# Longer rows for the W2 tiles and two spacers in SBUF, in a graph block of split-precision matmuls

## What was changed

The W2 tiles get rows of 384 elements (1536 bytes) instead of 258 (1032 bytes); the matmuls still read 258 of them. An unused tile of 64 bytes per partition is placed behind them, and one of 416 bytes in front of the zt tiles. Nothing else differs: the same instructions in the same order, on other addresses.

```diff
     W2N = D + 2
+    W2ROW = D + P
...
-        w2_hi, w2_lo = sb("w2_hi", [P, HC, W2N], F32R), sb("w2_lo", [P, HC, W2N], F32R)
+
+        w2_hi, w2_lo = sb("w2_hi", [P, HC, W2ROW], F32R), sb("w2_lo", [P, HC, W2ROW], F32R)
+        sb("spacer_x", [P, 16])
...
         x1 = sb("x1", [P, 2, GR, D])
+        sb("spacer_z", [P, 104])
         zt_hi, zt_lo = sb("zt_hi", [P, DC, GN], F32R), sb("zt_lo", [P, DC, GN], F32R)
...
-                                       (w2_hi[:, hc, :], w2_lo[:, hc, :]), hc == 0, hc == HC - 1)
+                                       (w2_hi[:, hc, 0:W2N], w2_lo[:, hc, 0:W2N]), hc == 0, hc == HC - 1)
```

## The program it belongs to

```python
# x [64,128,256], adj [64,128,128]
x = layernorm(x + softmax(inv_scale * mask * sum(q * (adj @ (k*mask)))) * (x @ Wv))
def hypergraph_conv(x, adj, W, b):          # H = (adj != 0)
    return Dn * (H @ (Be * (H.T @ (x @ W.T)))) + b
h = relu(hypergraph_conv(x, adj, W1, b1))   # 256 -> 512
h = layer_norm(h, gamma, beta)
y = hypergraph_conv(h, adj, W2, b2)         # 512 -> 256
x = layernorm(x + (y + x))
```

## Where the time went without the edit

| what | before |
|---|---|
| time, median of 3 runs | 409.8 us (409.39 to 409.85) |
| profiled execution | 409.26 us, its span 407.5 us |
| granted TensorE clock, mean | 0.996 |
| PE busy | 394.4 us, 97% of the span, 2704 matmuls |
| PE weight loads busy | 357.5 us, 88% |
| VectorE / ScalarE / GpSimd busy | 336.3 us (83%) / 283.5 us (70%) / 216.9 us (53%) |
| h W2 matmuls (three groups of 256) | 289, 285, 282 ns mean of one |
| W1 z matmuls (three groups of 128) | 419, 396, 395 ns mean of one |

### Its profile

The page is one execution under the profiler, slowest core; times in us unless marked ns, Lnnn a source line. Parts: engine busy times, 40 slices in busy tenths (PEclk is TensorE's granted clock), DMA queues, the critical chain, the costliest instruction groups (busy, mean ns, idle before and its releaser), DMA issues. The chain is left out here.

```text
span 407.5 us, 8053 instructions
## 1 busy us (share of the span) xinstructions
PE 394.4 (97%) x2704; PEld 357.5 (88%) x2704; DVE 336.3 (83%) x1098; ACT 283.5 (70%) x499; POOL 216.9 (53%) x200
## 2 busy tenths in 40 slices
PE   8899999999999999999999999999999999999893
PEld 7788989999898999989899998989999898999681
DVE  3576888897988889798988979798897979887875
ACT  3458576867859586785958678595868859585672
POOL 1563566565546656554665655556565555644122
PEclk9999999999999999999999999999999999999998
DMA  8821507151241615134161513415160341411102
GB/s 253 306 78 27 180 3 207 54 159 48 84 176 54 206 54 166 41 103 158 54 206 55 165 43 92 168 54 206 54 194 13 116 144 54 154 54 27 52 1 104
DMA packets 19489, 44.50 MB, mean 109 GB/s; under 512 B 4340, under 2 KB 4468, under 8 KB 19444
## 3 DMA queue, kind: packets, MB, share of 16 engines
q1 hardware_dynamic: 19160, 43.20, 32.1%
q10 hardware_dynamic: 288, 0.79, 0.6%
HBM read 35.56 MB, written 8.42 MB: 108 GB/s over the span
## 5 line engine op out<-in xcount | busy, mean ns | idle before, releaser
L266 PE MATMUL ps<-w_hi,h_lo 128*128 128x258 f32 x256 | 73.9, 289 | 0.0
L266 PE MATMUL ps<-w_hi,h_hi 128*128 128x258 f32 x256 | 73.0, 285 | 0.0
L266 PE MATMUL ps<-w_lo,h_hi 128*128 128x258 f32 x256 | 72.2, 282 | 0.0
L979 POOL TENSOR_TENSOR q<-sq 128x512 f32<-128x512 f32 x31 | 42.3, 1365 | 42.1 <-ACT sq L514 42.1
L266 PE MATMUL ps<-zt_hi,w_lo 128*128 128x512 f32 x128 | 53.6, 419 | 0.0
L507 ACT ACTIVATE h<-ps,vec_cols 128x512 f32<-128x512 f32 x64 | 43.8, 685 | 13.4 <-PE ps L266 11.8
L968 POOL TENSOR_TENSOR u_lo<-u,u_hi 128x512 fp32r<-128x512 f32 x28 | 36.2, 1291 | 29.8 <-ACT u_hi L521 25.4
L266 PE MATMUL ps<-zt_hi,w_hi 128*128 128x512 f32 x128 | 50.7, 396 | 0.0
L266 PE MATMUL ps<-zt_lo,w_hi 128*128 128x512 f32 x128 | 50.5, 395 | 0.0
L721 DVE TENSOR_TENSOR h_lo<-h,h_hi 128x512 fp32r<-128x512 f32 x64 | 44.1, 688 | 5.8 <-ACT h_hi L510 5.6
L266 PEld LDWEIGHTS ps<-w_lo,h_hi 128*128 128x128 f32 x256 | 48.8, 191 | 0.0
(11 more groups left out here) (118 smaller groups left out, 1115.5 us busy)
## 6 DMA issues: line engine op xcount, KB each, us to landing
xt_in<-in_xt SPq DMA_DIRECT2D x16, 512.0 KB, 7.5
x_in<-in_x SPq DMA_DIRECT2D x16, 512.0 KB, 6.8
out_x<-y SPq DMA_DIRECT2D x15, 512.0 KB, 2.6
at_in<-in_adj_t SPq DMA_DIRECT2D x16, 256.0 KB, 5.0
a_in<-in_adj SPq DMA_DIRECT2D x16, 256.0 KB, 5.2
mask_in<-in_nodemask SPq DMA_DIRECT2D x16, 256.0 KB, 5.9
dn_rows<-dn_dram SPq DMA_DIRECT2D x16, 256.0 KB, 4.2
f<-in_w_t SPq DMA_DIRECT2D x2, 512.0 KB, 8.9
```

The costliest lines, as they stand in the source:

```text
L266: mm = nc.tensor.matmul(o, w[a], m[b], start=first and j == 0, stop=last and j == 2)
L979: Q.tensor_tensor(q1[:, half, :], sq[:, 2 * half, :], sq[:, 2 * half + 1, :], ALU.add).then_inc(s["q1_ready"], 1)
```

## On the chip

New time over old: 0.9985, so close to no change.

The kernel takes 409.02 us (median of 18 runs, 408.0 to 409.4) against 409.56 us before (18 runs, 409.06 to 409.94). The ratio is 0.9985, 95% interval 0.9978 to 0.9992: 0.5 us less, where 6.6 us had been forecast (409.8 to 403.2). The profiled execution took 408.7 us.

A forecast was written before the change was run, and what follows sets the result against it. TensorE, busy 97%, was taken to bound the kernel. Savings of 5.3 us in h W2 and 1.7 us in W1 z, 7.0 us in sum, less 0.4 us, took 409.8 to 403.2 us, range 401.6 to 406.3.

The forecast's parts named there:

- TensorE bounds the kernel, its starts back to back with no wait: Whole kernel: TensorE busy 97% of the span, in steady state one matmul follows the next, so start-to-start distance counts.
- h W2 saves 6.9 ns on 768 matmuls, 5.3 us: Hidden layer times W2: 64 bytes between operands brings each matmul from 121.1 to 114.2 ns, saving 5.3 us.
- a nanosecond or two: h W2: what the two odd columns may keep; with possible new waits, 0.4 us was taken off the saving.
- W1 z saves 4.4 ns on 384 matmuls, 1.7 us: W1 z, 512 columns: 64 bytes between operands brings 234.4 ns to the t product's 230.0, saving 1.7 us.
- The other products keep their distances and so their pace: Other matmul pairs: the change leaves their operand distances alone, except the few transposes of q; no cost was counted.
- The slower side: h W2: w2 rows 1536 bytes apart slow every matmul to 130 ns, adding 6.9 us, 416.7 us; chance of slower 0.03.
- neither distance nor slip matters: h W2 and W1 z: operand distance and 8-byte row slip have no effect, time stays 409.8 us; within 0.2%, chance 0.09.
- VectorE has room: Pipeline step: VectorE, busy 83%, can take a step 0.4 us shorter than 23.7 us, though some waits may show.

## Afterwards

### Why the prediction was wrong

**The cause of the result.** The change was to give h W2 (the hidden layer times W2, four chains of 12 matmuls a step) the pace of x Wv by putting its two operands 64 bytes apart modulo 512, as those of x Wv are. h W2 hardly moved: 120.9 ns from one matmul's start to the next before, 120.8 after. Its matmuls move 258 columns, those of x Wv 256. With 10 of each 12 cut to 256 columns in the new layout (which leaves out most of the sum for the two mean columns), it fell to 116.1 ns, to 113.0 in one chain of each step, and the kernel to 407.14 us. With the same cut in the old layout it stayed at 119.7 ns and 408.80 us, and with the longer rows but without the 64 bytes at 120.0 ns and 409.11 us. So the new layout speeds up h W2 only where its matmuls have 256 columns, and the kernel lacks that. Why 258 columns run so, no run shows. Nor does any part the distance from the place: the spacer that sets the distance moves zt and h too.

What the kernel did gain, 0.5 us, came from the 416 bytes in front of zt alone (408.88 us with nothing else changed). W1 z got 50 ns a step quicker, a wait 28 ns shorter, and two other products took 48 ns back.

**That TensorE bounds the kernel, its starts back to back with no wait.** Right in the main: 97% busy before and after. One wait was overlooked, told below under VectorE.

**h W2 saves 6.9 ns on 768 matmuls, 5.3 us.** This is the step that failed. It took the pace of x Wv, added 0.9 ns for two columns, and put all the rest of the gap to the distance. The two columns are not 0.9 ns: in the new layout, between 113.0 ns in the fourth chain cut to 256 columns and 121 ns in the same chain at 258 lie 8 ns. The prediction allowed the odd columns "a nanosecond or two" and took 0.4 us off for them and for new waits; they cost the whole term. Measured gain of h W2: 7 ns a step over 48 matmuls, 0.1 us in all.

**W1 z saves 4.4 ns on 384 matmuls, 1.7 us.** Right for half of them. W1 z (four blocks of six matmuls a step) went from 160 bytes to 64, and its third and fourth blocks fell from 234.4 to 230.0 ns. The first block gained 12 ns for its six, and the second, right behind the last product, lost 10. In all 50 ns a step, 0.8 us.

**The other products keep their distances and so their pace.** The distances, nearly all (a few plain matmuls at the ends of the program changed theirs too); the pace, no. The last product (gp with u, 12 matmuls a step) kept its 64 bytes and went from 114 to 118 ns a matmul; x Wv, whose addresses modulo 512 are untouched, took 2.93 us instead of 2.85 in five steps. Together 48 ns a step, nearly what W1 z gave. Putting the last product back on its old places modulo 512 left it at 118 ns in 13 of 14 steps, so its place modulo 512 is not the cause. With the spacer in front of zt alone, x Wv lay on exactly its old addresses and took 2.93 us in six of 14 steps. Without that spacer, and with longer rows and 256 columns, the last product fell to 117 ns in one step. So matmuls of 256 columns show paces of 113 and 118 ns on the same addresses in one trace, and which they fall into differs from step to step. That points to how they are entered; what in it decides, beyond the blocks ahead of them having changed, no run has shown.

**The slower side.** The fear that rows 1536 bytes apart would slow h W2 to 130 ns did not come true; with and without them it is within a nanosecond (120.8 and 120.4 ns with the spacer in place). The time came within 0.2% of the one before, a case that had been given a chance of 0.09 on the ground that neither distance nor slip matters. It came for another reason: the layout does matter, to W1 z at 512 columns and to h W2 at 256.

**VectorE has room.** Right at this size, but there is less of it than 83% busy says. The trace before already has a wait: the third block of W1 z starts 0.05 us behind the end of VectorE's sum into f (198.51 + 1.23 = 199.74).

```profile
198.51 1.23 DVE L771 TENSOR_TENSOR f<-ps,base 128x1024 f32<-128x1024 f32 x1 [0.20 <-DVE base L761]
...
198.94 1.05 PE L332 MATMUL ps<-rr,ht 128*128 128x129 f32 x8
...
199.79 0.50 PE L266 MATMUL ps<-zt_hi,w_lo 128*128 128x512 f32 x1
```

From the g product to that block it is 0.85 us, and 0.81 in the steps without the wait. With 10 of 12 matmuls of h W2 cut to 256 columns in the new layout, this stretch grew by 71 ns a step against the kernel after, nearly a third of the 236 ns that h W2 gave.

The Trainium skill, page "TensorE: Matmul & The Clock Gate", section "Step-by-step: what each phase is for", says that loading the next tile's weights takes no SBUF read bandwidth from the running matmul. By that rule alone, where the two operands lie should not matter to the pace. Here it does: the third and fourth blocks of W1 z went from 234.4 to 230.0 ns a matmul with nothing changed but addresses, and the measurement decides. Whether the weight load is what takes the time, no run shows.

Section "Back-to-back issue gap" of the same page gives N / 2.4 + 2.5 ns for the gap of an isolated matmul of N columns, which it sets apart from a stream of weight loads and matmuls such as this kernel's. As an estimate that makes 109.2 ns for 256 columns and 110.0 for 258. No run here reaches it: the best steady pace is 113 ns, and at 258 columns 120.4 to 120.9 ns.

### What to carry to other kernels

When two products of a kernel run at different paces, list everything that differs between them before a layout is credited: here 258 columns against 256 hid the whole effect. Two columns appended to a matmul for a cheap side result can cost some nine times their share (8 ns against 0.9 here, in the new layout); price them in a run that drops them. And read the pace of every product after a layout change, since those whose relative addresses stayed can fall into another pace and take the gain back.

### What the runs showed of the hardware that was not expected

- With its operands 64 bytes apart modulo 512, a float32r matmul of 256 columns starts every 113 ns or every 118, and one of 258 every 120.8 ns; with 160 bytes between them, chains with 10 of 12 cut to 256 columns run at 120.0 ns. 272 columns take 123.6 ns, at a steady rhythm.
- In a chain that one matmul of 258 columns opens, it and the five of 256 behind it took 118 ns each, and the next five 114.
- Matmuls on unchanged addresses have two paces in one trace: x Wv 118.1 and 113.3 ns. In the kernel after, the slow one lasted over the first five steps of 24 us.
- The starts are repeated to a nanosecond or so from step to step (h W2 of three graphs took 4.354 or 4.355 us in every steady step before), so that differences of 4 ns a matmul can be read from a single trace, except in a product that shows both paces.
